# ScalarE's order in an attention step: exponential ahead of both unit copies

## What was changed

ScalarE did in each step the first half of the unit copies, then the exponential, then the other half. Now it does the exponential directly behind the high heads (and, in four steps, the layer norm's output), and all unit copies of the step behind it. No other engine's program changes.

```diff
@@ -483,12 +483,10 @@
                 if s in LN_TURN_AT:
                     h_raw_out(LN_TURN_AT[s])
                 units = next_units(s)
-                for unit in units[:len(units) // 2]:
-                    proj_copy(unit)
                 exp(s)
                 if s in LN_TURN_AT:
                     h_high(LN_TURN_AT[s])
-                for unit in units[len(units) // 2:]:
+                for unit in units:
                     proj_copy(unit)
                 if s == 0:
                     split_high("wv", 0, INNER, w_loaded["wv", 0])
```

## The computation

```python
DIM, HEADS, DHEAD, CTX_DIM = 128, 16, 64, 96      # 64 tokens a sequence
def _attn(x, ctx, Wq, Wk, Wv, Wo, bo):
    q, k, v = x @ Wq, ctx @ Wk, ctx @ Wv          # split into 16 heads of 64
    sim = einsum('bihd,bjhd->bhij', q, k) * DHEAD ** -0.5
    attn = softmax(sim, axis=-1)
    return einsum('bhij,bjhd->bihd', attn, v).reshape(b, n, 1024) @ Wo + bo
h = _ln(x, g1, be1); x = _attn(h, h, Wq1, Wk1, Wv1, Wo1, bo1) + x
h = _ln(x, g2, be2); x = _attn(h, context, Wq2, Wk2, Wv2, Wo2, bo2) + x
h = _ln(x, g3, be3); a, gate = split(h @ Wp + bp)
x = a * gelu(gate) @ W2 + b2 + x
```

## The kernel as it stood

| | before |
|---|---|
| time, median of 3 runs | 194.57 us |
| time of the profiled execution | 194.12 us |
| its span, slowest core | 192.3 us |
| TensorE busy, of the span | 180.3 us (94%) |
| VectorE busy | 137.0 us (71%) |
| ScalarE busy | 127.2 us (66%) |
| GpSimd busy | 69.8 us (36%) |

### Profiler output for the unedited kernel

One profiled execution on the slowest core, in us unless ns is written; L12 is line 12 of the kernel. 1 busy time (PEld: TensorE's weight loads), 2 busy tenths in 40 slices (PEclk: granted clock), 3 DMA queues, 4 the chain that ended last, 5 costly groups with the idle time before them and its releaser, 6 DMA issues.

```text
span 192.3 us, 6819 instructions; the slowest of 8 cores (186.9 to 192.3 us)
## 1 busy us (share of the span) xinstructions
PE 180.3 (94%) x2884; PEld 151.9 (79%) x2884; DVE 137.0 (71%) x280; ACT 127.2 (66%) x238; POOL 69.8 (36%) x117
## 2 busy tenths in 40 slices
PE   6659999989999999999999999999998899999995
PEld 6558889867777787778777787778886789799994
DVE  0350988779747669977776798887749989764752
ACT  3066888978855577877775679777744966866350
POOL 1170169684444404475440063840005360054100
PEclk9956999999999999999999999999999999999999
DMA  5892335040000000000000000000000000000101
GB/s 104 223 301 82 109 57 209 5 114 2 3 3 0 3 3 0 3 0 3 5 3 0 3 2 3 3 3 0 3 0 3 5 3 0 3 3 0 40 20 55
DMA packets 4110, 6.67 MB, mean 35 GB/s; under 512 B 976, under 2 KB 2384, under 8 KB 4080
## 3 DMA queue, kind: packets, MB, share of 16 engines
q1 hardware_dynamic: 3648, 5.97, 11.1%
q10 hardware_dynamic: 432, 0.27, 0.6%
HBM read 5.71 MB, written 0.52 MB: 32 GB/s over the span
## 4 chain that ended last, share of the span: by engine, by line
PE 63%; DVE 11%; POOL 9%; issue 8%; DMA 4%; ACT 3%; ACTq 0%; POOLq 0%
PE proj_ps L662 12%; PE proj_ps L663 9%; PE proj_ps L664 9%; PE scores_ps L728 7%; PE turn_ps L742 4%; PE heads_ps L755 4%; DMA be_col<-in_ln_b 4%; PE heads_ps L812 4%; PE sum_ps L662 4%; PE sum_ps L664 3%; PE sum_ps L663 3%; POOL z L318 3%; POOL h_lo L325 3%; DVE row_max L562 3%; DVE probs L565 2%
## 5 line engine op out<-in xcount | busy, mean ns | idle before, releaser
L562 DVE TENSOR_REDUCE row_max<-scores_ps 128x8 f32<-128x512 f32 x32 | 22.0, 687 | 19.8 <-PE scores_ps L728 19.8
L447 ACT ACTIVATE heads_hi<-heads_ps 128x512 fp32r<-128x512 f32 x32 | 19.2, 600 | 24.4 <-PE heads_ps L755 24.3
L571 DVE TENSOR_REDUCE row_sum<-probs 128x8 f32<-128x512 f32 x32 | 21.9, 683 | 11.6 <-ACT probs L441 10.9
L728 PEld LDWEIGHTS scores_ps<-keys,queries 64*64 64x64 f32 x1024 | 17.9, 134 | 11.7 <-issue 7.1
L575 DVE TENSOR_TENSOR probs<-probs,row_inv 128x512 f32<-128x512 f32 x32 | 23.3, 728 | 1.1
L582 DVE TENSOR_TENSOR heads_lo<-heads_ps,heads_hi 128x512 fp32r<-128x512 f32 x32 | 21.8, 682 | 2.3 <-ACT heads_hi L447 2.3
L307 POOL TENSOR_TENSOR var_eps<-mean_var,eps_sb 128x2 f32<-128x2 f32 (+1 forms) x8 | 1.6, 200 | 60.1 <-DVE mean_var L540 60.1
L441 ACT ACTIVATE probs<-probs 128x512 f32<-128x512 f32 x32 | 20.1, 627 | 5.0 <-DVE probs L565 5.0
L565 DVE TENSOR_TENSOR probs<-scores_ps,row_max 128x512 f32<-128x512 f32 x32 | 22.1, 692 | 1.1
L728 PE MATMUL scores_ps<-keys,queries 64*64 64x64 f32 x1024 | 22.2, 224 | 0.6 <-ACT queries L431 0.6
L431 ACT ACTIVATE queries<-proj_ps 128x512 f32<-128x512 f32 x32 | 19.0, 594 | 5.6 <-PE proj_ps L664 5.5
(11 more groups left out here) (118 smaller groups left out, 418.1 us busy)
## 6 DMA issues: line engine op xcount, KB each, us to landing
wo_raw<-in_wo SPq DMA_DIRECT2D x2, 512.0 KB, 6.4
wq_raw<-in_wq SPq DMA_DIRECT2D x2, 256.0 KB, 7.3
wv_raw<-in_wv SPq DMA_DIRECT2D x1, 512.0 KB, 8.7
wq_raw<-in_wq SPq DMA_DIRECT2D x1, 512.0 KB, 3.9
wp_raw<-in_wp SPq DMA_DIRECT2D x1, 512.0 KB, 6.5
out_y<-xs SPq DMA_DIRECT2D x8, 64.0 KB, 1.5
c_raw<-in_ctxT SPq DMA_DIRECT2D x1, 384.0 KB, 8.6
wk_raw<-in_wk SPq DMA_DIRECT2D x1, 384.0 KB, 3.9
```

The source lines that it names most:

```text
L562: dve.tensor_reduce(top, sc, AX_X, ALU.max).then_inc(max_done, 1)
L571: dve.tensor_reduce(row_sum[:, s % 2, :], e, AX_X, ALU.add).then_inc(norm_sum_done, 1)
L728: mm = pe.matmul(scores_ps[c * SEQ:(c + 1) * SEQ, r, (2 * j + b) * SEQ:(2 * j + b + 1) * SEQ], queries[rows, chunk, cols], keys[rows, chun ...
```

## Timing with the edit

Run time went up by 5.9%.

With the change the kernel takes 205.5 us, the median of 4 runs, against 193.87 us for the kernel before, also 4 runs. The ratio is 1.059, with a 95% interval of 1.047 to 1.071: slower by 5.9%. The ratios here leave out executions in a slower state, in which the cores of one die show a lower granted clock, as in one of the four after the change, which took 216.93 us.

A forecast was written before the change was run, and what follows sets the result against it. The prediction took TensorE to set the pace through the middle of the kernel. It added 20 steps x 0.40 = 8.0 us to 194.57 us before, giving 202.5 us, with a range of 198.0 to 206.0.

The forecast's parts named there:

- The path: Between 45 and 150 us TensorE sets the pace; the first unit's later copy delays the values product, and nothing gives this back.
- the way it named to the other side: Most steps have more slack, TensorE loses nothing, 0.9 us of waits go: 193.7 us; chance of within 2% was 0.14.
- The size of one step: In steps 0 to 25, first unit's copy 0.65 us later, less 0.25 slack: values product waits 0.40 us.
- The count: Of steps 0 to 25, whose order changes, 20 count in full at 0.40 us each: 8.0 us.
- What it gives back: Between 45 and 150 us, an earlier exponential saves at most 0.9 us of TensorE's waits for transposed and normalised probabilities.
- The sum: Whole kernel: 194.57 us before plus 8.0 us for 20 steps, given as 202.5 us, range 198.0 to 206.0.

## Review

### Why the prediction was right, and which term was too small

The main cause: the change put ScalarE's exponential ahead of the copy that frees a PSUM buffer which TensorE needs next. Attention runs in 32 steps, numbered from 0; in each TensorE makes the scores, up to three projections of later work (units) and the values, and ScalarE copies units and values out of PSUM. TensorE has two buffers for these products (first unit, second unit, values), so the values product waits for the copy of the first unit, and where a step has three units, the third one does. In the kernel before that copy was done just in time. With the change TensorE waits for it in 24 of the 26 steps from 0 to 25, and those 26 steps took 136.10 us in place of 123.55 in the profiled executions: 12.55 us. The kernel went from 193.87 to 205.5 us.

- **The path.** The prediction said that TensorE sets the pace in the middle, that the later copy would hold up the values product, and that nothing gives the delay back. That held, and the way it named to the other side, that most steps have more slack and the kernel ends at 193.7 us, did not come about. A representative step grew from 5.23 to 5.67 us, and when the output products were moved ahead of the values product, with ScalarE's order left as changed, such steps were back at 5.22 and 5.23 us and the whole kernel at 1.037 of the time before, in place of 1.059. The Trainium skill, page PSUM — Partial Sum Buffer, section Engine vs sequencer instructions, says that ScalarE's queue is strictly first in, first out and that matmuls start in program order. This trace agrees on both: in the representative step the copy's input was done at 106.03 us, but the copy stood behind the exponential until 106.74, and the output products did not pass the waiting values product until the program put them ahead of it.
- **The size of one step.** Predicted: the first copy 0.65 us later, a slack of 0.25, so 0.40 us a step. The copy did begin 0.65 us later (2.75 us behind the start of the scores, before 2.10). The product begins 0.63 us behind the start of its copy, 0.03 more than the copy's own 0.60, so the slack was 0.22, and a plain step lost 0.43 to 0.48 us. The exponential's slot on ScalarE was 0.54 us, against 0.53 assumed. The Trainium skill's page ScalarE: Activation LUTs, section What ACT_TABLE_LOAD costs, gives 186 ns plus 0.833 ns an element for an activation with immediate scale and bias, and an overlap of about 93 ns with the next; for 512 elements that is an estimate of 0.61 us and a slot of 0.52. The trace has 0.63 and 0.54.
- **The count.** This term failed: "20 steps in full", 8.0 us, on the ground that the first steps wait for loads and norms anyway and that steps with extra transposes have more slack. All 26 steps together lost 12.55 us.
  - The first eight lost 40.51 - 36.39 = 4.12 us. Their waits for loads lie ahead of the scores of step 0, and within them TensorE waited only twice for a norm's low part, 0.36 and 0.37 us, which cannot hide a late copy in eight steps. The four with three units lost 0.62 to 0.84 us each, two plain ones 0.42 and 0.45. The one with a layer norm's output, which the change also puts ahead of the copies, lost 0.83. One became 0.43 us shorter, as two waits of TensorE that it had before, 0.24 and 0.37 us, are gone.
  - Of the steps with extra transposes, the two in which sums are transposed did have slack (0.06 and 0.07 us lost) and two with a norm's transposes had some (0.32 and 0.33 us lost), but the step behind each transposed sum lost 1.29 us. There VectorE is late with the subtraction, since it adds a residual and takes the norm's statistics first, and the copy, which used to ignore VectorE, now stands behind an exponential that waits for it: ScalarE idled 1.22 us for the subtraction. With the old order and only that wait put ahead of the first copy, such a step grew by 0.83 us, and the kernel took 1.016 of the time before.
- **What it gives back.** Predicted: at most 0.9 us. Of TensorE's waits between 45 us and the end of the projections, the 0.5 us for transposed probabilities went, and the 0.4 us for normalised ones stayed. With the exponential behind all copies instead, 0.7 us later than before in a plain step, steps 8 to 25 took 86.84 us against 87.16 and the kernel 1.003 of the time before (0.999 to 1.007): there the exponential was not on the path, so an earlier start was worth nothing. In the first eight steps that order cost 1.59 us.
- **The sum.** 202.5 us predicted (194.57 + 8.0 is 202.57), 205.5 measured, inside the range of 198.0 to 206.0 but near its upper end, for the reason of the count. The total is closer than the term: the steps lost 4.55 us more than predicted, but the time before came out at 193.87 with a fourth run, and the kernel grew by 11.6 us and not by the steps' 12.55. That part of the closeness is luck.

It stays open how the loss of the first eight steps divides between ScalarE's time on the exponential and the wait for its input. With only the wait put ahead of the first copy, they lost about 1.9 us of the 4.12 on the six cores without another stall; no run measured the other part alone.

### What to carry to other kernels

An in-order engine that drains buffers for the engine that sets the pace should drain first: before moving anything ahead of such a copy, find which product next needs the buffer, and compare the delay with the slack between the copy's end and that product's start. An instruction moved ahead of it brings two costs: its own time, and the wait for its own input, which is largest in the steps where the other engine is late. If the copy must be late, put work that needs none of these buffers between. Here output products did that: the kernel took 1.037 of the time before in place of 1.059, at a price of 1.39 us at the last step, whose output products then came too early for their input.

### What the runs showed of the hardware that was not expected

A wait on the row of a matmul can show less than half of what was lost: the values product of a plain step shows 0.19 us with the change, where the step grew by 0.44, since the modelled end of the transposes ahead of it reached into the gap. The weight load of the same product showed 0.42.

With the old order and only the wait for the subtraction added, TensorE stood still within the 32 products of one step's scores on two of eight cores, for 0.57 and 0.34 us, and no other engine ended the gap. The step took 5.05 and 4.85 us there and 4.35 to 4.37 on the others. The cause stays open; a loss read from one core can hold such a stall, so it is worth comparing cores.
